# Both halves of the batch in one projection stage and one heads stage of the narrow attention layers

## The diff under test

`stage_narrow_qkv` and `stage_narrow_heads` are called once in a narrow layer, with the whole batch: sixteen jobs (those of the first half first), which go around the eight banks, and sixteen units. `qparts` and `kparts` are twice as wide and now lie over all of `qT` and `kT`; the context tokens therefore lie in the unused half of the attention weights. In the last layer the masks of both halves are turned and copied at the start of the one heads stage.

```
-    with nc.sbuf_tensor("qparts", [P, GN, TOK], F32R) as c.qparts, \
-            nc.sbuf_tensor("kparts", [P, GN, TOK], F32R) as c.kparts:
+    with nc.sbuf_tensor("qparts", [P, GN, HALVES * TOK], F32R) as c.qparts, \
+            nc.sbuf_tensor("kparts", [P, GN, HALVES * TOK], F32R) as c.kparts:
...
-    c.ctx = c.kT[:, 0:2, :].rearrange("p f (t n) -> p (f t) n", n=D)
+    c.ctx = c.wa[:, 1, 0:TILES * D].rearrange("p (t n) -> p t n", n=D)
...
-        jobs = [(c.kparts, wk, c.ctxT, 1, g) for g in range(GN)] + [(c.qparts, wq, c.xT, 0, g) for g in range(GN)]
+        halves = [slice(h * TOK, (h + 1) * TOK) for h in range(HALVES)]
+        jobs = [(dst[:, g, tok], w, x[:, tok], j, g) for tok in halves
+                for dst, w, x, j in ((c.kparts, wk, c.ctxT, 1), (c.qparts, wq, c.xT, 0)) for g in range(GN)]
...
-                pe.matmul(c.ps[i][:, :], w[:, g * P:(g + 1) * P], x[:, :], start=True, stop=True).then_inc(done, 1)
-            pe.wait_ge(freed, 1)
+                if i >= 8:
+                    pe.wait_ge(freed, i - 7)
+                pe.matmul(c.ps[i % 8][:, :], w[:, g * P:(g + 1) * P], x, start=True, stop=True).then_inc(done, 1)
+            pe.wait_ge(freed, len(jobs) - 7)
             keep_clock(pe, c, c.ps[0], TAIL_FILL)
...
-    n = NB * GN
+    n = B * GN
...
-                    for b in range(NB):
+                    for b in range(B):
...
-                    mm.then_inc(mask_turned, 1)
+                        if b % NB == NB - 1:
+                            mm.then_inc(mask_turned, 1)
...
-                    pe.wait_ge(mask_copied, 1)
+                    pe.wait_ge(mask_copied, HALVES)
...
-                act.wait_ge(mask_turned, 1)
-                act.copy(turned_mask.rearrange("p b t q -> p (b t q)"),
-                         bank(0)[:, :].bitcast(BF16)).then_inc(mask_copied, 1)
+                for h in range(HALVES):
+                    act.wait_ge(mask_turned, h + 1)
+                    act.copy(turned_mask[:, h * NB:(h + 1) * NB, :, :].rearrange("p b t q -> p (b t q)"),
+                             bank(h)[:, :].bitcast(BF16)).then_inc(mask_copied, 1)
...
-        for h, v in enumerate(halves):
-            stage_narrow_qkv(nc, v, c.w0q, c.w0r, None, awaited=[(c.constants, 16 * len(constant_loads(c, A)))] if h == 0 else ())
-            stage_narrow_heads(nc, v, lambda b: v.len_bias[:, b, :])
+        stage_narrow_qkv(nc, c, c.w0q, c.w0r, None, awaited=[(c.constants, 16 * len(constant_loads(c, A)))])
+        stage_narrow_heads(nc, c, lambda b: c.len_bias[:, b, :])
...
-        for v in halves:
-            stage_narrow_qkv(nc, v, c.w3[:, 0, :], c.w3[:, 1, :], c.b3)
-            stage_narrow_heads(nc, v, lambda b: c.no_bias[:, :], row_mask=v.m_full)
+        stage_narrow_qkv(nc, c, c.w3[:, 0, :], c.w3[:, 1, :], c.b3)
+        stage_narrow_heads(nc, c, lambda b: c.no_bias[:, :], row_mask=c.m_full)
```

More of the change, by code:

```diff
@@ L682, in _ @@
                 bl = 0.0 if bias is None else c.b3low[:, j, g:g + 1]
-                act.activation(c.whole[:, i % 2, :], c.ps[i][:, :], ACT.Identity, bias=b).then_inc(whole, 1)
-                act.activation(c.low[:, i % 2, :], c.ps[i][:, :], ACT.Identity, bias=bl,
+                act.activation(c.whole[:, i % 2, :], c.ps[i % 8][:, :], ACT.Identity, bias=b).then_inc(whole, 1)
+                act.activation(c.low[:, i % 2, :], c.ps[i % 8][:, :], ACT.Identity, bias=bl,
                                scale=c.parts[:, 2 * j:2 * j + 1]).then_inc(freed, 1)
@@ L695, in _ @@
                 dve.wait_ge(freed, i + 1)
-                dve.scalar_tensor_tensor(out=dst[:, g, :], in0=c.whole[:, i % 2, :], scalar=c.parts[:, 2 * j + 1:2 * j + 2],
+                dve.scalar_tensor_tensor(out=dst, in0=c.whole[:, i % 2, :], scalar=c.parts[:, 2 * j + 1:2 * j + 2],
                                          in1=c.low[:, i % 2, :], op0=ALU.mult, op1=ALU.add).then_inc(joined, 1)
@@ L843, in stage_narrow_heads @@
     masked = c.roped[:, :, :].rearrange("p j (t k) -> p (j t) k", k=S)
-    turned_mask = c.u[:, :, :].rearrange("p t n -> p (t n)").bitcast(BF16).rearrange("p (b t q) -> p b t q", b=NB, t=QT)
+    turned_mask = c.u[:, :, :].rearrange("p t n -> p (t n)").bitcast(BF16).rearrange("p (b t q) -> p b t q", b=B, t=QT)
     def rows(u):
@@ L939, in _ @@
                 if i == 0 and row_mask is not None:
-                    for b in range(NB):
+                    for b in range(B):
                         for kt in range(QT):
                             for t in range(QT):
-                                at = ((b * QT + kt) * QT + t) * P
-                                mm = pe.transpose(bank(0)[:, :].bitcast(BF16)[:, at:at + P],
+                                at = ((b % NB * QT + kt) * QT + t) * P
+                                mm = pe.transpose(bank(b // NB)[:, :].bitcast(BF16)[:, at:at + P],
                                                   row_mask[:, b * QT + t, kt * P:(kt + 1) * P], c.ident_bf[:, :])
-                    mm.then_inc(mask_turned, 1)
+                        if b % NB == NB - 1:
+                            mm.then_inc(mask_turned, 1)
                 if i < 2:
@@ L1008, in _ @@
                     act.wait_ge(mixed, j)
-                    act.copy(c.on[:, g, b * S:(b + 1) * S], bank(mix_at(j - 1))[:, 0:S]).then_inc(taken, 1)
+                    act.copy(c.oT[:, GN * (b // NB) + g, b % NB * S:(b % NB + 1) * S], bank(mix_at(j - 1))[:, 0:S]).then_inc(taken, 1)
 def stage_wide_attention(nc, c, w, masked, bias, norm, fetch, awaited):
```

## The computation

```
for layer in 0..3:
    x = x + tanh(g_xattn[layer]) * attention_layer(layernorm(x), ctx_1024)
    x = x + tanh(g_ffn[layer]) * ffn_layer(layernorm(x))

# layer 0: q, k, v = x @ Wq.T, ctx @ Wq.T, ctx @ Wq.T      (16 heads of 8)
score = einsum('bhqd,bhkd->bhqk', q, k) / sqrt(128)
score = where(key < lens, score, -1e9);  out = softmax(score) @ v

# layer 3: q = x @ Wq.T + bq, k = ctx @ Wk.T + bk, v = ctx @ Wv.T + bv
scores = einsum('bhqd,bhkd->bhqk', q, k) / sqrt(8)
scores = where(attn_mask == 0, -60000, scores);  out = (softmax(scores) @ v) @ Wo.T + bo
```

## The kernel as it stood

| what | measured |
|---|---|
| profiled execution: own time / span | 1318.59 us / 1316.8 us |
| busy PE / DVE / ACT | 1190.6 / 905.7 / 703.5 us |
| first narrow layer: units 4 to 8, start of softmax to start of softmax (65.38 to 79.20, over 4) | 3.46 us |
| its one slow interval, from the second unit to the third (57.27 to 61.97) | 4.70 us |
| last narrow layer: the same (1116.65 to 1136.25, over 5) | 3.93 us |
| last narrow layer, second half: first interval of its softmax (1160.84 to 1163.95) | 3.11 us |
| copy of the turned mask, last narrow layer, one each half | 1.01 us |
| first layer, second half: 8 fillers at the end of the projections | 1.04 us |
| idle TensorE from there to the first score of the heads | 3.37 us |
| 18 fillers right after that score | 3.46 us |
| granted clock, 47.4 to 82.0 us / 82.0 to 94.0 us / 94.0 to 140.0 us | 0.90 / 1.00 / 0.96 |

### Its profile

The page is one execution under the profiler, slowest core; times in us unless marked ns, Lnnn a source line. Parts: engine busy times, 40 slices in busy tenths (PEclk is TensorE's granted clock), DMA queues, the critical chain, the costliest instruction groups (busy, mean ns, idle before and its releaser), DMA issues. The chain is left out here.

```text
span 1316.8 us, 24370 instructions
## 1 busy us (share of the span) xinstructions
PE 1190.6 (90%) x8140; PEld 783.4 (59%) x8140; DVE 905.7 (69%) x3343; ACT 703.5 (53%) x1937; POOL 298.9 (23%) x600
## 2 busy tenths in 40 slices
PE   6888789989999999999989999989999978897895
PEld 2445566755756756756756756756757744354584
DVE  4777456688777678788587678488688467687531
ACT  2566223337747458657448568458467326752232
POOL 5000000003505304406204306205316100001335
PEclk8899788999999999999999999999999968999998
DMA  6100000020020020010010010100000050001042
GB/s 187 59 2 2 1 1 0 1 83 1 1 65 1 1 82 1 1 65 1 26 58 1 2 65 1 60 24 1 2 1 2 1 168 1 1 2 37 17 117 31
DMA packets 40663, 38.68 MB, mean 29 GB/s; under 512 B 3561, under 2 KB 33823, under 8 KB 40540
## 3 DMA queue, kind: packets, MB, share of 16 engines
q1 hardware_dynamic: 37792, 34.66, 8.5%
q0 software_dynamic: 2384, 2.44, 1.1%
q10 hardware_dynamic: 364, 0.02, 0.0%
HBM read 34.15 MB, written 3.96 MB: 29 GB/s over the span
## 5 line engine op out<-in xcount | busy, mean ns | idle before, releaser
L1281 POOL TENSOR_SCALAR probsT<-probsT,pair_inv 128x256 f32<-128x256 f32 x256 | 117.2, 478 | 684.5 <-DVE pair_inv L1190 684.2
L1205 DVE COPY probsT<-bank 128x512 f32<-128x512 f32 x192 | 127.9, 678 | 46.0 <-PE bank L1099 46.0
L1281 POOL TENSOR_SCALAR roped<-roped,pair_inv 128x256 f32<-128x256 f32 x256 | 116.8, 478 | 77.5 <-DVE pair_inv L1190 77.5
L1079 PE MATMUL bank<-kT,qT 64*128 64x256 f32 x1024 | 130.0, 391 | 0.0
L1114 PE MATMUL bank<-probsT,v_tok 128*64 128x256 f32 x1024 | 124.6, 385 | 0.0
L1079 PEld LDWEIGHTS bank<-kT,qT 64*128 64x128 f32 x1024 | 92.9, 186 | 29.8 <-issue 17.0
L1146 PE MATMUL bank<-w_attn,xT 128*128 128x512 f32 x192 | 96.7, 633 | 13.1 <-PEq L1510 6.1
L1250 DVE TENSOR_REDUCE pair_neg_max<-bank 128x2 f32<-128x512 f32 x128 | 80.1, 683 | 23.0 <-PE bank L1079 23.0
L1114 PEld LDWEIGHTS bank<-probsT,v_tok 128*64 128x64 f32 x1024 | 67.8, 136 | 45.6 <-issue 15.9
L1137 PEld LDWEIGHTS bank<-ident,roped 128*128 128x128 f32 x512 | 54.9, 141 | 53.6 <-DVE roped L1221 35.7
L639 PE MATMUL bank<-iota,ones_bf 128*128 128x256 bf16 x581 | 80.6, 300 | 5.4 <-PEq L1418 4.2
(11 more groups left out here) (360 smaller groups left out, 2445.7 us busy)
## 6 DMA issues: line engine op xcount, KB each, us to landing
w_attn<-in_L_xattn_Wq SPq DMA_DIRECT2D x4, 512.0 KB, 4.0
w_attn<-in_L_xattn_Wk SPq DMA_DIRECT2D x4, 512.0 KB, 5.1
w_attn<-in_L_xattn_Wv SPq DMA_DIRECT2D x4, 512.0 KB, 6.1
w_attn<-in_L_xattn_Wo SPq DMA_DIRECT2D x4, 512.0 KB, 7.3
ew<-in_L_xattn_ff_w SPq DMA_DIRECT2D x8, 256.0 KB, 2.9
w_attn<-in_L_xattn_cWq SPq DMA_DIRECT2D x4, 512.0 KB, 4.0
w_attn<-in_L_xattn_cWk SPq DMA_DIRECT2D x4, 512.0 KB, 4.9
w_attn<-in_L_xattn_cWv SPq DMA_DIRECT2D x4, 512.0 KB, 6.3
```

What stands on the lines that cost most here:

```text
L1079: mm = pe.matmul(scores[2 * p + u][:, t * S:(t + 1) * S], c.qT[r, g, (b * QT + t) * P:(b * QT + t + 1) * P], c.kT[r, g, b * S:(b + 1) * S] ...
L1205: dve.tensor_copy(c.probsT[:, s, :], turn_bank(4 * k + s)[:, :]).then_inc(copied, 1)
L1281: done = pool.tensor_scalar(p, p, c.pair_inv[:, k % 2, s, t:t + 1], 1.0, ALU.mult, ALU.mult)
```

## Forecast, written ahead of the run

Bound by a ScalarE-VectorE chain with TensorE waiting, then by the boundary between the halves. Savings of 10.1 and 10.8 us, together 20.8 us, less 2.3 us, give about 18.5 us: 1301.2 us predicted, between 1298 and 1306.

## Timing with the edit

The edit saved 1.5% of the run time.

The kernel takes 1300.1 us (1298.54 to 1302.15, four runs), before it 1319.64 us in the same comparison: a ratio of 0.9853, with a 95% interval from 0.9835 to 0.9870, some 19.5 us less. The forecast was 1301.2 us. The profiled execution after the change took 1302.15 us with a span of 1300.4 us.

What follows compares the result with a forecast made beforehand.

Steps and rivals of the forecast that it cites:

- The main cause: Both narrow layers: joining the halves removes one drain, two stage boundaries and one refill each; about 18.5 us saved after deductions.
- Gap less jobs less one unit: Softmax gap at the halves' boundary less eight jobs and one unit: 10.1 us first narrow layer, 10.8 us last, 20.8 us.
- a chain between ScalarE and VectorE: Where the change acts, this chain was taken to bound the kernel, with TensorE waiting in it; no size of its own.
- The deduction of 2.3 us: Taken back from 20.8 us: about 0.8 us for refill already recovered, the rest for second mask copy and colder TensorE.
- short first interval: Second half's first softmax interval was shorter than a steady one, so part of the refill was already recovered: about 0.8 us.
- second turned mask: Second copy of the turned mask costs about 1 us, mostly hidden behind the first maxima.
- colder TensorE: Start of the heads: fillers end some 7.7 us earlier, against 3.4 us idle before; shares the deduction's rest with the mask.
- The strongest other side: Clock stays low through the heads: 32 units at 4.7 us, some 35 us more, near 1336 us; doubted, any slowdown 0.03.

## Afterwards

### Why the prediction was right, and where its steps missed

**The main cause.** Each half of a narrow layer ran its own projection stage (eight jobs) and its own heads stage (eight units), and the second half paid again for what is neither a job nor a unit: draining the last units, two stage boundaries, and refilling the pipeline of the heads. Joining the halves takes that off the path. From first projection job to last copied output the first narrow layer fell from 91.24 to 81.84 us and the last from 101.46 to 92.40 us, 18.46 us together, while VectorE (905.7 and 905.8 us) and ScalarE (703.5 and 703.2 us) did the same work. Each part alone gives a part of it: with only the projections joined the kernel took 1311.8 us, with only the heads joined 1307.88 us, against 1319.54 us before and 1300.1 us with both.

**Gap less jobs less one unit: right.** The prediction took the distance between the softmaxes on either side of the halves' boundary, left the eight jobs and one unit interval in it, and had 20.8 us to save in the two layers. After the change the ninth softmax of the first layer follows the eighth by 3.51 us where that distance was 22.36 us, and the ninth job the eighth by 1.12 us. The premise that a chain between ScalarE and VectorE paces the units was not tested by a run; in 24 us of steady units after the change VectorE was busy 22.44 us and ScalarE 18.68 us (second row of the fence below).

**The deduction of 2.3 us: right in its sum, wrong in its parts.** The prediction took 2.3 us back, 0.8 us for a short first interval and 1.5 us for the second turned mask and a colder TensorE. The trace gives back 2.3 us too (20.8 - 18.46), but as 1.5 us and 0.85 us: two errors of some 0.7 us cancelled, so that the sum came out is luck. (1319.87 less 18.5 is 1301.4 us, where 1301.2 us was forecast.) The parts:
- the second half's short first softmax interval was deducted in the last layer alone (0.8 us). It was short in the first layer as well, 2.81 us (from softmax to softmax, 101.56 to 104.37) against 3.46 us, so the term is 1.5 us.
- the second turned mask was sized as ScalarE's copy and held to be mostly hidden. The copies are hidden: both end by 1106.50, and ScalarE then idles 4.31 us. But TensorE's eight further transposes stand ahead of the filler matmuls that `keep_clock` issues: the 16 took 1.89 us where 8 took 1.03 us, and the distance from the last job to the first softmax grew from 11.58 to 12.43 us. With the second half's masks left out it was 11.95 us, so the transposes are worth 0.5 us.
- the colder TensorE was expected to cost the remainder after 7.7 us of idle time. In the first layer the idle time was 5.52 us and cost nothing against the first half before, which began with a cold stretch too: from the last job to the third softmax it took 16.87 us, and 17.00 us there. In the last layer, with 7.52 us idle, the 0.37 us that the transposes leave of the growth go with a later return of the clock; but in another execution, with 7.54 us idle and eight transposes, the clock came back earlier and the same distance was 11.10 us, less than the 11.58 us before. So no cost of the longer idle time is shown.

**The strongest other side: it did not come.** The clock was to stay at its lower level through the heads, with 4.7 us a unit and 1336 us in all. (By the unit intervals of the profile, sixteen units 1.24 us longer and sixteen 0.77 us longer, that would have been some 32 us more and not 35.) One interval of the first layer took 4.77 us (67.52 to 72.29), as one of 4.70 us had before; behind it the clock is back, at 1.00 from 72.0 to 117.2 us, and in the last layer from 1109.5 to 1174.0 us. Two stretches of the first layer after the change (PE, PEld, DVE, ACT, POOL busy and count, granted clock, DMA share, GB/s):

```profile
68.00:72.00 4.00, 3.80 (x44) 1.88 (x44) 2.01 (x7) 2.33 (x6) 0.00 (x0) 0.59 0.01 4
...
76.00:100.00 24.00, 22.02 (x351) 12.66 (x350) 22.44 (x57) 18.68 (x43) 0.00 (x0) 1.00 0.01 2
```

**What the prediction left out.** It told the refill as pipeline latency alone. Part of what was removed was a second cold start of TensorE. In a run that joined only the projections, heads follow heads directly, TensorE idles 0.73 us between them and the granted clock is 1.00; the refill from first score to first softmax took 5.90 us in the first layer and 6.53 us in the last. In the kernel before it had taken 6.99 and 8.16 us, behind 3.4 and 4.4 us of idle time, with the clock at 0.82 and 0.68 on the mean. With only the heads joined TensorE had idled 2.57 us, the clock was 1.00 all the same, and the refill of the first layer took 5.91 us. Nor is the gain paid back later: with the projections alone joined the clock stayed at 1.00 from the first score of the second half to the last copy (90.30 to 123.00 us). So the refill goes with the clock and not with the stage ahead of it, and by these traces, one execution each, some 2.7 us of the gain are the clock's, the rest drain, boundaries and latency.

The time fell 19.5 us by the medians and 18.46 us in the narrow layers; the last microsecond lies within what the executions of the same kernel differ (1298.54 to 1302.15 us).

### What to carry to other kernels

Where two equal passes run through the same pair of stages, the price of the second pass beyond its work is read directly as the distance of the steady operation across the boundary, less the work that stays and one steady interval; here that gave 20.8 us against 18.46 us. Then look at what the merged stage puts ahead of the first work of the engine that restarts last: a few transposes ahead of the filler matmuls cost 0.5 us here, what a copy on another engine did not. And a boundary's price holds a part that depends on the clock in which its neighbour leaves TensorE: 2.7 us of the refills here. Before such a part is read from one trace, compare it with another execution of the same work, as one start here differed by 0.85 us between two. The two boundaries taken alone saved 7.7 and 11.7 us and both together 19.5 us: that boundaries add up otherwise than one by one is not shown here.

### What the runs showed of the hardware that was not expected

The cost of TensorE's clock at the start of the first layer's heads moves about, and in three executions with 5.5 us of idle TensorE ahead of the heads it hardly changed in size. After the change the first softmax came 9.29 us behind the last job and one later interval took 4.77 us; with the projections alone joined, and with the masks turned once, the first softmax came 10.47 us behind it and that interval took 3.41 us. To the third softmax it is 16.87, 16.69 and 16.68 us. A single slow interval in one trace is therefore no sign that the kernel lost time against another one. It is no constant: with the heads alone joined, behind 2.57 us of idle time, the clock was 1.00 up to the first softmax, one later interval took 4.72 us all the same, and the third softmax came 15.91 us behind the last job.
